# Orders inside the first attention, at its ramp and its end, and idle products on TensorE

**Trace summary.** The page is one execution under the profiler, slowest core; times in us unless marked ns, Lnnn a source line. Parts: engine busy times, 40 slices in busy tenths (PEclk is TensorE's granted clock), DMA queues, the critical chain, the costliest instruction groups (busy, mean ns, idle before and its releaser), DMA issues.

```text
span 568.1 us, 9705 instructions
## 1 busy us (share of the span) xinstructions
PE 514.2 (91%) x3250; PEld 437.9 (77%) x3250; DVE 403.6 (71%) x1076; ACT 270.4 (48%) x670; POOL 183.3 (32%) x284
## 2 busy tenths in 40 slices
PE   2998896884899999999999999999999998999995
PEld 1555554763689899899899898898999887889784
DVE  4599988485257677677676676776677875688773
ACT  1233333573356466566566466565566653212120
POOL 3557865144012121121121211121121211456565
PEclk9999999696699999999999999999999999999998
DMA  7410000000000000000000000000000000000000
GB/s 174 155 25 23 22 24 0 2 1 1 0 1 1 1 2 1 1 2 1 2 0 2 1 1 1 2 0 1 2 2 1 1 1 1 2 20 9 10 18 20
DMA packets 6912, 7.62 MB, mean 13 GB/s; under 512 B 1872, under 2 KB 6032, under 8 KB 6864
## 3 DMA queue, kind: packets, MB, share of 16 engines
q1 hardware_dynamic: 6864, 7.01, 4.3%
HBM read 5.96 MB, written 1.05 MB: 12 GB/s over the span
## 4 chain that ended last, share of the span: by engine, by line
PE 73%; DVE 16%; issue 4%; ACT 2%; POOL 2%; DMA 1%; SPq 0%; POOLq 0%; DVEq 0%; ACTq 0%
PE PS L1282 13%; PE PS L266 13%; PE PS L268 11%; PE PS L267 11%; PE PS L1238 5%; PE PS L1090 3%; PE PS L1080 3%; PE PS L1240 3%; PE PS L1078 2%; PE PS L1195 1%; PE PS L1059 1%; DVE rank L781 1%; PE PS L1251 1%; DVE top L780 1%; DVE mid L697 1%
## 5 line engine op out<-in xcount | busy, mean ns | idle before, releaser
L402 POOL TENSOR_SCALAR_AFFINE_SELECT pT<-pT 128x256 f32<-128x256 f32 x128 | 49.2, 408 | 228.1 <-ACT pT L542 228.1
L554 ACT CAST q_hi<-PS 1x128 fp32r<-1x128 f32 x256 | 66.2, 259 | 100.9 <-PE PS L1251 98.7
L1282 PE MATMUL PS<-U,pT 128*128 128x129 f32 x768 | 96.3, 275 | 0.3 <-DVE X L852 0.3
L1282 PEld LDWEIGHTS PS<-U,pT 128*128 128x128 f32 x768 | 91.7, 193 | 0.4 <-issue 0.4
L852 DVE SCALAR_TENSOR_TENSOR X<-PS,rden,X 128x128 f32<-128x128 f32 x256 | 78.1, 347 | 4.5
L824 DVE TENSOR_TENSOR q_lo<-PS,q_hi 128x512 fp32r<-128x512 f32 x64 | 44.3, 692 | 41.3 <-ACT q_hi L533 40.9
L835 DVE TENSOR_REDUCE negm<-PS 128x2 f32<-128x512 f32 x64 | 44.4, 693 | 39.2 <-PE PS L1240 39.1
L542 ACT ACTIVATE pT<-PS 128x768 f32<-128x768 f32 x64 | 52.0, 812 | 24.8 <-PE PS L268 24.5
L1238 PE MATMUL PS<-x_hi,q_hi 128*128 128x256 f32 (+1 forms) x256 | 47.9, 298 | 0.0
L266 PE MATMUL PS<-q_lo,x_hi 128*128 128x512 f32 (+1 forms) x128 | 44.3, 346 | 0.5 <-ACT q_hi L554 0.5
L267 PE MATMUL PS<-q_hi,x_lo 128*128 128x512 f32 (+1 forms) x128 | 43.5, 340 | 0.0
(11 more groups left out here) (203 smaller groups left out, 1207.9 us busy)
## 6 DMA issues: line engine op xcount, KB each, us to landing
U<-in_wraw SPq DMA_DIRECT2D x4, 512.0 KB, 5.6
wstage<-in_wcut SPq DMA_DIRECT2D x16, 104.0 KB, 2.0
out<-X SPq DMA_DIRECT2D x8, 128.0 KB, 1.9
X<-in_x SPq DMA_DIRECT2D x1, 640.0 KB, 5.8
X<-in_x SPq DMA_DIRECT2D x1, 256.0 KB, 3.9
expand<-in_c_expand SPq DMA_DIRECT2D x1, 256.0 KB, 3.9
wqkv<-in_wqkv SPq DMA_DIRECT2D x1, 192.0 KB, 2.4
X<-in_x SPq DMA_DIRECT2D x1, 128.0 KB, 2.5
```

The costliest lines, as they stand in the source:

```text
L402: last = pool.affine_select(out=blk, in_=blk, compare_op=ALU.is_ge, fill=0.0, base=0, pattern=[[0, 2], [1, 128]], channel_multiplier=-1)
L554: last = act.copy(q_hi[0:1, k % RING, h, 128 * c:128 * c + 128], PS[row:row + 1, 1, 0:128])
L1282: last = pe.matmul(Y[:, h, c, :], pT[:, k % 2, o:o + 128], u129[:, p // 2 % RING, kt, 2 * (p % 2) + h, :], start=(kt == 0), stop=(kt == c))
```

**Starting point.**

| | before |
|---|---|
| time, median of 3 runs | 567.93 us (567.91 to 569.52) |
| the profiled execution, its own time | 569.79 us |
| its span | 568.1 us |
| PE busy | 514.2 us (91%) |
| DVE busy | 403.6 us (71%) |
| ACT busy | 270.4 us (48%) |
| POOL busy | 183.3 us (32%) |
| chain that ended last: PE, DVE, issue | 73%, 16%, 4% |
| granted PE clock 80 to 100, 100 to 110 us | 0.92, 0.50 |
| granted PE clock 120 to 130, 130 to 135, 135 to 145 us | 1.00, 0.60, 0.50 |
| granted PE clock 145 to 150, 150 to 160, 160 to 200 us | 0.70, 0.83, 1.00 |
| PE busy 160 to 200, 200 to 300 us | 39.52 of 40, 98.84 of 100 |
| DVE busy 40 to 80 us | 36.53 of 40 |

**Reference program.**

```python
def attention0(x):                     # linear attention, 16 heads of 8, causal
    q, k, v = phi(x @ Wq), phi(x @ Wk), x @ Wv          # phi = elu + 1
    S_t = sum(k_s v_s for s <= t);  z_t = sum(k_s for s <= t)
    return ((S_t . q_t) / max(z_t . q_t, 1e-6)) @ Wout

def experts0(x):
    gate = softmax(x @ wg + bg);  keep the 2 largest of 8
    route = masked / masked.sum(over the sequences) * B
    for each sequence and expert: the K tokens of the largest route
    out[token] += gelu(x @ W1[e] + b1[e]) @ W2[e] + b2[e]

def attention1(x):                     # softmax attention, 16 heads of 64
    kv = (x @ w_kv_down) @ w_kv_up
    return softmax(mask(q k^T / 8)) v @ w_out

def experts1(x):                       # swiglu, shared plus 8 experts, 2 chosen
    return shared(x) + sum(w_se * (h(x) @ w2[e].T))

x += attention0(LN(x)); x += experts0(LN(x))
x += attention1(LN(x)); x += experts1(LN(x))
```

**Patch.** It changes orders and adds idle products; nothing that the reference needs is left out or computed in another way.

- Start: TensorE issues 16 products of ones with ones (`keep_awake`) as soon as the ones are set, and then waits for two weight loads, not for five; the other three are waited for ahead of the first sums. VectorE takes the second and the third part of the first statistics after chunk 1 and chunk 3 in place of ahead of chunk 0 and after chunk 1; GpSimd takes the root of the third part inside the pipeline.
- Inside the first attention: ScalarE and TensorE turn the finished sequence back (`turned1`, `turn1`) earlier in a step, ScalarE applies the next layer norm (`apply1b`) first in a step, VectorE aggregates it one step sooner, and GpSimd's root for it comes first.
- Its end: the first two products of keys and values are issued behind chunk 14's output (lag 4, both) in place of one at lag 6 and one behind the pipeline. They go to other PSUM banks.
- Behind it: the experts' hidden layer, which ran as one block, alternates with the products of the weights.
- Ahead of the second attention: 10 more products of ones behind `outputs0(0, 5)`; its two opening steps are written out, with the scores of step 0 ahead of the projection of step 1, and the side work `slot(-1)` later.

```diff
@@ -31,6 +31,8 @@
 EXPERT_BANKS = (4, 5, 7, 4)
+KEYS_BANKS = (7, 5, 7, 6)
+AWAKE = 16
@@ -128,7 +130,7 @@
         x1T = sb("x1T", [128, B, S])
-        x1n = kvT[:, 0, 0:C, :]
+        x1n = kvT[:, 1, 0:C, :]
         U = sb("U", [128, RING * C * 4 * UW])
@@ -156,7 +158,7 @@
-        names = """ld_x0 ld_x1 ld_x2 ld_w0 ld_w1 ld_w2 ld_st0 ld_st1 ones w_split w_hi out_done
+        names = """ld_x0 ld_x1 ld_x2 ld_w0 ld_wa ld_w1 ld_w2 ld_st0 ld_st1 ones w_split w_hi out_done
             s1_va s1_rs s3_va s3_rs s3_res nh s1_xn s1_xn1 s1_xT s1_xTs s1_qkv s1_rel s1_exp s1_vs s1_phi s1_kv s1_pre s1_mul
@@ -277,7 +279,7 @@
             for dst, src in ((causal, c_causal), (wo0, wout0), (wg0, wgate0)):
-                sp.dma_start(dst[:], src).then_inc(s["ld_w0"], 16)
+                sp.dma_start(dst[:], src).then_inc(s["ld_wa"], 16)
             for n in range(2):
@@ -356,7 +358,12 @@
-            for part, T in enumerate(PARTS):
+            def last_root(k, c, b):
+
+                if k == 1:
+                    root("s1", len(PARTS), PARTS[-1])
+
+            for part, T in enumerate(PARTS[:-1]):
                 root("s1", 1 + part, T)
@@ -371,7 +378,7 @@
-            chunks(pool, ((2, key_values), (2, cut_low), (2, fold_out), (7, root1)))
+            chunks(pool, ((7, root1), (2, key_values), (2, cut_low), (2, last_root), (2, fold_out)))
             def made_low(i):
@@ -381,11 +388,13 @@
             pool.wait_ge(s["s2_rt"], C)
+            for i in range(2):
+                made_low(i)
             pool.memset(b2b, 0.0).then_inc(s["s3_b2"], 1)
                                ALU.mult).then_inc(s["s3_b2"], 1)
-            for i in range(8):
+            for i in range(2, 8):
                 made_low(i)
@@ -458,6 +467,17 @@
             act.activation(warm[:], ones[0:1, 0:1], ACT.Exp)
+            def keys_values(i):
+
+                act.wait_ge(s["m_kv"], i + 1)
+                act.activation(kvT[:, i // 2, 4 * (i % 2):4 * (i % 2) + 4, :], PS[:, KEYS_BANKS[i], :].rearrange("p (k a) -> p k a", k=4),
+                               ACT.Copy, scale=1.0 if i // 2 else float(HD) ** -0.5).then_inc(s["m_kvs"], 1)
+
+            def first_keys(k, c, b):
+                if k == NT - 1:
+                    keys_values(0)
+                    keys_values(1)
+
@@ -477,19 +497,13 @@
-            chunks(act, ((1, turned_tokens), (5, turned_output), (1, exponentials), (2, cut_high), (8, apply1b), (9, turned1)))
+            chunks(act, ((8, apply1b), (1, turned_tokens), (5, turned_output), (9, turned1), (1, exponentials), (2, cut_high), (5, first_keys)))
-
-            def keys_values(i):
-
-                act.wait_ge(s["m_kv"], i + 1)
-                act.activation(kvT[:, i // 2, 4 * (i % 2):4 * (i % 2) + 4, :], PS[:, 7 - i % 2, :].rearrange("p (k a) -> p k a", k=4),
-                               ACT.Copy, scale=1.0 if i // 2 else float(HD) ** -0.5).then_inc(s["m_kvs"], 1)
@@ -501,17 +515,16 @@
             act.wait_ge(s["ld_w1"], 16 * 12)
-            keys_values(0)
             act.wait_ge(s["s2_d"], 1)
             act.activation(gb_[:], ga[:], ACT.Exp).then_inc(s["s2_e"], 1)
-            keys_values(1)
-            for i in range(B):
-                gelu(i)
             made_high(0)
             made_high(1)
+            gelu(0)
+            gelu(1)
             keys_values(2)
             for i in range(2, 8):
+                gelu(i)
                 made_high(i)
@@ -615,7 +628,12 @@
-            a_steps(act, (high_queries, beginning, exps, slot, maxima, keep_values, gates), last=NK)
+            high_queries(-2)
+            keep_values(-2)
+            high_queries(-1)
+            maxima(-1)
+            keep_values(-1)
+            a_steps(act, (high_queries, beginning, exps, slot, maxima, keep_values, gates), first=0, last=NK)
             hidden_high(0, 0)
@@ -668,7 +686,6 @@
             moments1(0)
-            moments1(1)
@@ -679,8 +696,8 @@
                                 ALU.subtract, ALU.mult).then_inc(s["s1_xn"], 1)
-                if k == 1:
-                    moments1(2)
+                if k in (1, 3):
+                    moments1(1 + k // 2)
@@ -734,7 +751,7 @@
-            chunks(v, ((4, times_queries), (4, sums), (7, aggregate1), (6, statistics1), (0, apply1), (4, guard), (2, features), (4, attention),
+            chunks(v, ((4, times_queries), (4, sums), (6, statistics1), (0, apply1), (4, guard), (6, aggregate1), (2, features), (4, attention),
                        (5, residual1)))
@@ -979,7 +996,11 @@
-            a_steps(v, (low_queries, row_max, slot, add_heads, layers, gates), last=NK)
+            low_queries(-2)
+            row_max(-1)
+            low_queries(-1)
+            slot(-1)
+            a_steps(v, (low_queries, row_max, slot, add_heads, layers, gates), first=0, last=NK)
             hidden(0, 0)
@@ -1068,6 +1089,8 @@
                 pe.wait_ge(s["s1_kv"], k + 1)
+                if k == 0:
+                    pe.wait_ge(s["ld_wa"], 16 * 3)
                 if k >= 2:
@@ -1090,8 +1113,14 @@
-            pe.wait_ge(s["ld_w0"], 16 * 5)
+            def keep_awake(bank, count):
+
+                for _ in range(count):
+                    pe.matmul(PS[:, bank, 0:128], ones[:], ones[:], start=True, stop=True)
+
             pe.wait_ge(s["ones"], 1)
+            keep_awake(5, AWAKE)
+            pe.wait_ge(s["ld_w0"], 16 * 2)
             def turn1(k, c, b):
@@ -1121,20 +1150,21 @@
                     o = 128 * (4 * (i % 2) + t)
-                    last = pe.matmul(PS[:, 7 - i % 2, 128 * t:128 * t + 128], w[:, o:o + 128], wdt[:], start=True, stop=True)
+                    last = pe.matmul(PS[:, KEYS_BANKS[i], 128 * t:128 * t + 128], w[:, o:o + 128], wdt[:], start=True, stop=True)
                 last.then_inc(s["m_kv"], 1)
-                if k != NT - 1:
-                    return
-                pe.wait_ge(s["ld_w2"], 16 * 5)
-                pe.wait_ge(s["m_fold"], 2)
-                pe.wait_ge(s["s1_phi"], NT)
-                keys_values(0)
-
-            chunks(pe, ((5, turn_output), (1, turn_tokens), (3, states), (5, project_output), (1, project1), (10, logits1), (2, carry), (9, turn1),
-                        (6, first_keys)))
+                if k == NT - 1:
+                    pe.wait_ge(s["ld_w2"], 16 * 5)
+                    pe.wait_ge(s["m_fold"], 2)
+                    pe.wait_ge(s["s1_phi"], NT)
+                    keys_values(0)
+                    pe.wait_ge(s["s1_mul"], NT)
+                    keys_values(1)
+
+            chunks(pe, ((5, turn_output), (1, turn_tokens), (3, states), (9, turn1), (5, project_output), (1, project1), (10, logits1), (2, carry),
+                        (4, first_keys)))
@@ -1160,22 +1190,20 @@
             pe.wait_ge(s["s1_o"], NT)
-            keys_values(1)
-            for i in range(5):
-                hidden0(i)
+            multiplied(0)
+            multiplied(1)
+            hidden0(0)
+            hidden0(1)
-            for i in range(5, B):
-                hidden0(i)
-            multiplied(0)
-            multiplied(1)
             keys_values(2)
             for i in range(2, 8):
+                hidden0(i)
                 multiplied(i)
@@ -1202,6 +1230,7 @@
             outputs0(0, 5)
+            keep_awake(3, 10)
             turn_s3(0, 4)
@@ -1349,7 +1378,14 @@
-            a_steps(pe, (project, beginning, scores_t, slot, scores, attend, turn_max, values), last=NK)
+            project(-2)
+            values(-2)
+            scores(-1)
+            project(-1)
+            turn_max(-1)
+            slot(-1)
+            values(-1)
+            a_steps(pe, (project, beginning, scores_t, slot, scores, attend, turn_max, values), first=0, last=NK)
             hidden(0, (2,))
```

**Outcome.** New time over old: 0.9839, so faster.

| | before | changed |
|---|---|---|
| time, median | 568.36 us (567.91 to 569.52, 4 runs) | 559.81 us (558.49 to 561.78, 4 runs) |
| ratio to before | | 0.9839, 95% interval 0.9807 to 0.9871 |
| the profiled execution, its own time | 569.79 us | 559.34 us |
| its span | 568.1 us | 557.6 us |
| PE, DVE, ACT, POOL busy | 514.2, 403.6, 270.4, 183.3 us | 519.6, 402.4, 270.5, 183.3 us |

The changed kernel is faster: by 8.6 us by the medians, by 10.5 us between the two traces. Its four executions lie 3.3 us apart.

What follows compares the result with a forecast made beforehand. After the first 160 us TensorE, busy 99 us of 100, bounds the kernel, so opening gains should reach the end. Gains of 4.5, 2.5, 2.5, 1.2 and 2 us sum to 12.7 us, slightly reduced: 556 us, between 551.5 and 561.5.

Steps and rivals of the forecast that it cites:

- Start: Before chunk 0's first product: idle products bring full clock to six sums, fewer waits and no blocking root give some 2.5 us; 4.5 us total.
- Inside: First attention: earlier copy of the turned sequence removes four TensorE waits, 4.8 us; VectorE, busy 36.5 of 40 us, caps gain at 2.5 us.
- gaps may let the clock fall again: Unsized reservation on the whole sum: TensorE gaps may lower its clock, so a little is taken off 12.7 us.
- End: End of first attention, ahead of the gate: a weights' product between the sequences' last turns moves into a TensorE gap; 2.5 us.
- Route's turn: Behind the hidden layer's products, where VectorE idles 1.73 us for the route's turn: 1.2 us gained; the 16 rounds behind it stay.
- Ahead of the second attention: Clock 0.50 there may rise by ten idle products; first scores skip waiting for a second projection, maxima come sooner: 2 us.

**Why the prediction was right in its sum and wrong in two of its steps.**

The prediction was 556 us, between 551.5 and 561.5 us, 12 us less than before; 559.81 us came out, 8.6 us less by the medians and 10.5 us in the traces. TensorE is busy 98.8 us of 100 from 200 to 300 us and 97.4% of 300 to 500 us in both kernels, and what the first 150 us gain reached the end but for 0.8 us, as it was put.

The main cause of the measured gain is that the start and the opening of the second attention got shorter, by 4.85 us and 3.9 us of the 11.3 us that the trace shows gained by then. The start's part comes from the orders: fewer loads awaited, statistics later, one root of 2 us out of GpSimd's way. With these alone put back, idle products kept, the first product with the queries came at 20.14 us in place of 15.20 us (16.02 to 16.22 us in four more kernels with the changed start), and the kernel took 562.60 us in place of 559.81 us. The opening's part is mostly the clock: with the ten idle products alone taken out, the way from the spread of the chosen tokens to the first exponentials took 20.30 us in place of 17.26 us, and the kernel took 562.12 us.

Step by step:

- Start, 4.5 us expected, of which about 2 us from the clock that the 16 idle products should bring: the size was right (4.85 us in this trace), that cause was wrong. The six sums took 2.20 us in place of 4.21 us in the changed kernel's trace, but 3.66 to 3.90 us in four kernels with the same instructions in their start, where the first product with the queries came at 16.02 to 16.22 us and the lead was 3.8 to 4.0 us. The clock rose during the idle products and was down again by the sums. TensorE takes its instructions in their order, and the idle products hold it until 7.8 us when its first operand is ready at 5.6 us. With them alone taken out, the sums took 3.74 us and the first product with the queries came at 15.59 us: 0.4 us later than in the changed kernel's trace, and 0.4 to 0.6 us sooner than in the four others; the kernel took 558.67 us, no difference that the times can show. What was left out of the sum is the wait behind them, and that the clock may be down again before the sums, 5 us later.
- Inside, 2.5 us expected from an earlier copy: this step failed. The waits of 4.8 us did go, but the lead did not grow. With the old orders alone put back, the four waits were there again, 4.8 us, and from chunk 2 to chunk 15 it took 64.42 us, with the new ones 64.80 us where the clock stayed up. The freed TensorE only came sooner to its next waits, for VectorE's features (3.8 us in place of 2.4 us) and for GpSimd's product (2.5 us in place of 0.8 us), while VectorE, busy 36.5 of 40 us before, waited 6.5 to 6.6 us for the projected output where the clock stayed up, and 8.2 us in the changed kernel's trace, in place of 5.3 us. The prediction used VectorE's load as a cap and not as the bound.
- Also inside, 1.85 us lost that were not in the sum, though "gaps may let the clock fall again" was: behind a gap of 2.04 us at 51.8 us the granted clock fell to 0.66, and six products took 3.87 us in place of 2.2 us. The gap is the new orders' own: with the old ones it is 1.13 us, in the kernel before and in the changed kernel with these orders alone put back, and neither has the fall. Of the seven traces (the changed kernel and six that differ from it in one part) three have the fall: the changed kernel's, the one without the 16 products and the one with the old start. Two of the other four have the same gap unfilled, 2.05 and 2.00 us, and the clock stayed 1.00. What makes the clock fall in one and not in the other is open. The Trainium skill, "TensorE: Matmul & The Clock Gate", Part 1, says that the chip's watch on TensorE's activity runs freely and does not start with the kernel, so that the point at which the clock rises moves from run to run. The traces agree on the rise: the same 16 idle products took between 5.84 and 6.72 us in five kernels with the same start. That the falls come and go for the same reason is not shown.
- End, 2.5 us expected: 2.6 us. The product between the turns had taken 1.91 us at half clock, and went into a gap where two of them took 2.03 us at full clock. Of the 2.6 us, 0.8 us belong to the new orders behind the last chunk (10.87 us against 11.63 us with the old ones), which the prediction had booked inside. The rest, like the next two steps, is read from the traces and was not put back in a run.
- Route's turn, 1.2 us expected: 1.0 us; VectorE's idle time ahead of the ranking fell from 1.73 to 0.74 us.
- Between ranking and spread 0.7 us came that were not in the sum: the two VectorE operations that make the masks of the chosen tokens took 1.54 us together in place of 2.27 us. Before, GpSimd subtractions ran beside both of them (1.01 and 1.34 us), now beside one (0.28 and 1.34 us; in the six other traces the first is the long one, 1.25 to 1.39 us).
- Ahead of the second attention, 2 us expected: 3.9 us, mis-sized. The clock gave 3.0 us, the order 0.7 us (17.93 us with the old order of the opening steps against 17.26 us). The prediction had counted the maxima of step 0, and not that two more projections and the transposed scores behind them ran at half clock up to 154.5 us.

The sum by the trace is 4.85 - 1.71 + 2.57 + 0.99 + 0.72 + 3.90 = 11.32 us, less 0.8 us in the tail, where the clock fell for a few microseconds behind a gap of 2.04 us, as it didn't behind the same gap of 2.05 us in the trace of before. Between the traces that is 10.5 us; the medians differ by less because the profiled execution of before, 569.79 us by its own time, was longer than all four timed ones, and that of the changed kernel, 559.34 us, one of its shorter two.

That the sum came so near is partly luck. The 2.5 us that the inside did not give, and the 1.85 us that it lost, were made up by 1.9 us more in the opening, by 0.7 us at the masks, and in this trace by 0.8 to 1.0 us more at the start than the same start gave elsewhere.

**What to carry to other kernels.**

Idle products that raise TensorE's clock cost their own time in an in-order queue. Here they paid where the engine had nothing ready for as long as they ran (the opening: 3.0 us gained for 0.3 us of delay), and gave nothing sure where the first operand was ready before they ended and the work they were meant for came 5 us behind them (the start: between 0.4 us gained and 0.6 us lost). A wait that disappears from the profile is a gain only if the engine behind it then finds its next operand: follow the loop over two engines and two steps before counting it. After each change compare the granted clock stretch by stretch, as a fall of the clock can take back what an order has won, and look at more than one trace before a stretch of one is called the change's work: here the same instructions took 2.20 us in one trace and 3.9 us in three others.

**What was not expected of the hardware.**

- The granted clock reads 1.00 in 10 to 20 us of the kernel before and of the one without the 16 products, although the six sums take 4.21 and 3.74 us there, and 1.95 us later. In the first microseconds the length of a known product shows the clock, and that row may not: in the four kernels with the same start it does (0.83 in 10 to 20 us, with sums of 3.66 to 3.90 us).
- The 16 idle products (32 instructions) took 6.72 us in the changed kernel's trace and 6.28, 6.03, 5.95 and 5.84 us in four kernels with the same start: the clock rose at another point each time. The six sums about 5 us behind them took 2.20, 3.66, 3.90, 3.90 and 3.89 us in the same order: the only trace in which the clock rose too late to help the idle products is the only one in which it was still up for the sums.
- A VectorE operation on 16 elements a partition took 1.87 us, against a median of 0.17 us over its 16 places, beside a GpSimd subtraction of 2.00 us (51.26 to 53.26 us) and ended with it. The Trainium skill, "SBUF — State Buffer", section "SBUF: two separate sides", has VectorE and GpSimd share a pair of ports that VectorE needs in its two-port modes, or with two inputs in SBUF against a GpSimd operation that reads SBUF: whichever starts first holds the pair for its whole instruction while the other is blocked. The trace agrees in the times, GpSimd from 51.26 us and VectorE from 51.42 to 53.29 us; it does not show the mode of the VectorE operation.
